# Edge arrays in DRAM with a partition's four rows as one piece, row transfers in 112 and 13 partitions, and stores on ScalarE's queue

## The edit

A chunk of an edge array in DRAM is now addressed as `(p t) f` and not as `(t p) f`: a partition's four rows lie behind each other. The map holds the new positions, by another `iota`. The edge attributes, an input, keep their order. Each transfer of edge rows becomes two, of partitions 0 to 111 and 112 to 124, with 32 in place of 16 for its semaphore. The store of the mean moves from SyncE's queue to ScalarE's in the target pass, and in the edge update the store of the queries and the load of the source features do. The stages of SyncE's lists come in another order, and in the edge update its store of rows stands 5 steps behind the load's start. The map units are dealt out otherwise: 13 are left for the start of the edge update before, 7 after.

```diff
+HEAD = 112
+def move_edges(eng, to, rows, sema):
+
+    for part in (slice(0, HEAD), slice(HEAD, TP)):
+        eng.dma_start(to[part], rows[part]).then_inc(sema, 16)
...
-                nc.gpsimd.iota(edgei[:, :], pattern=[[TP, NT]], base=0, channel_multiplier=1)
+                nc.gpsimd.iota(edgei[:, :].rearrange("p (c t) -> p c t", t=TE), pattern=[[CE, ECH], [1, TE]], base=0, channel_multiplier=TE)
...
         def edge_rows(a, c):
+            return a[ds(c * CE, CE), :].rearrange("(p t) f -> p t f", t=TE)
+
+        def edges_in_order(a, c):
             return a[ds(c * CE, CE), :].rearrange("(t p) f -> p t f", p=TP)
...
-        M_EVERY, M_FIRST, M_SCAN, M_TARGET, M_NORM, M_NODES = 6, 8, 10, 16, 19, 87
+        M_EVERY, M_FIRST, M_SCAN, M_TARGET, M_NORM, M_NODES = 5, 10, 12, 20, 23, 93
...
-                    sp.dma_start(ea[k], edge_rows(edge_attr, c)).then_inc(b_attr[k], 16)
+                    move_edges(sp, ea[k], edges_in_order(edge_attr, c), b_attr[k])
...
-                    sp.dma_start(edge_rows(xs_d, c), gx[k]).then_inc(b_xs[k], 16)
+                    move_edges(sp, edge_rows(xs_d, c), gx[k], b_xs[k])
...
-                pipelined(sp, NCH, [(0, load), (2, load_attributes, ECH), (4, keep_rows, ECH), (8, keep_features, ECH)])
+                pipelined(sp, NCH, [(8, keep_features, ECH), (0, load), (2, load_attributes, ECH), (4, keep_rows, ECH)])
...
-                    sp.dma_start(edge_rows(xd_d, there(c)), gx[c % RING]).then_inc(e_xd[c % RING], 16)
-
-                def keep_mean(c, k):
-                    sp.wait_ge(e_agg, c + 1)
-                    sp.dma_start(edge_rows(agg_d, there(c)), pair[k][:, :, 128:256]).then_inc(e_ast[k], 16)
-                pipelined(sp, ECH, [(0, load), (1, keep), (7, keep_mean)])
+                    move_edges(sp, edge_rows(xd_d, there(c)), gx[c % RING], e_xd[c % RING])
+
+                pipelined(sp, ECH, [(0, load), (1, keep)])
...
-                pipelined(act, ECH, [(1, normalize), (2, evacuate), (3, put), (0, std)])
+
+                def keep_mean(c, k):
+                    act.wait_ge(e_agg, c + 1)
+                    move_edges(act, edge_rows(agg_d, there(c)), pair[k][:, :, 128:256], e_ast[k])
+                pipelined(act, ECH, [(4, keep_mean), (1, normalize), (2, evacuate), (3, put), (0, std)])
...
-                pipelined(sp, ECH, [(0, load_features), (3, load_rows), (8, keep_rows), (12, keep_queries)])
+                    move_edges(sp, edge_rows(x1_d, c), xd[c % HX], h_keep[c % HX])
+                pipelined(sp, ECH, [(5, keep_rows), (0, load_rows)])
...
+                def keep_queries(c, k):
+                    after(act, h_put, c)
+                    act.dma_start(whole(q_d, c), qo[c % 2]).then_inc(h_qst[c % 2], 16)
+
+                def load_features(c, k):
+                    after(act, h_y, c, HF)
+                    act.dma_start(hs[c % HF], whole(hs_d, c)).then_inc(h_hs[c % HF], 16)
+                for c in range(3):
+                    load_features(c, c)
+                pipelined(act, ECH, [(2, elu_source), (2, elu_target), (10, keep_queries), (5, logs), (8, evacuate),
+                                     (6, normalize_source), (5, roots), (0, mean),
+                                     (0, lambda c, k: load_features(c + 3, k), ECH - 3), (9, put)])
...
-                    sp.dma_start(x1[k], edge_rows(x1_d, c)).then_inc(i_x1[k], 16)
+                    move_edges(sp, x1[k], edge_rows(x1_d, c), i_x1[k])
```

More of the change, by code:

```diff
@@ L456, in keep_features @@
                     sp.dma_start(whole(hs_d, c), hT[k]).then_inc(b_hs[k], 16)
-                pipelined(sp, NCH, [(0, load), (2, load_attributes, ECH), (4, keep_rows, ECH), (8, keep_features, ECH)])
+                pipelined(sp, NCH, [(8, keep_features, ECH), (0, load), (2, load_attributes, ECH), (4, keep_rows, ECH)])
                 for k in range(4):
-                    sp.wait_ge(b_xs[k], 16 * in_slot(k))
+                    sp.wait_ge(b_xs[k], 32 * in_slot(k))
                     sp.wait_ge(b_hs[k], 16 * in_slot(k))
@@ L548, in free @@
                     if c >= 4:
-                        pool.wait_ge(b_xs[k], 16 * (c // 4))
+                        pool.wait_ge(b_xs[k], 32 * (c // 4))
                 ready, transfers = fetches(pool, srci, x, gx, free, b_load)
@@ L615, in transpose @@
                     pe.wait_ge(b_norm, nth(c))
-                    pe.wait_ge(b_attr[k], loaded(c, k))
+                    pe.wait_ge(b_attr[k], loaded(c, k, 2))
                     pe.wait_ge(b_ht, nth(c, 2))
@@ L667, in target_rows @@
                     pool.wait_ge(e_norm, c - RING + 1)
-                    pool.wait_ge(e_xd[c % RING], 16 * (c // RING))
+                    pool.wait_ge(e_xd[c % RING], 32 * (c // RING))
                 for t in range(TE):
@@ L769, in keep @@
                     sp.wait_ge(e_load[c % RING], 16 * TE * (c // RING + 1))
-                    sp.dma_start(edge_rows(xd_d, there(c)), gx[c % RING]).then_inc(e_xd[c % RING], 16)
-                def keep_mean(c, k):
-                    sp.wait_ge(e_agg, c + 1)
-                    sp.dma_start(edge_rows(agg_d, there(c)), pair[k][:, :, 128:256]).then_inc(e_ast[k], 16)
-                pipelined(sp, ECH, [(0, load), (1, keep), (7, keep_mean)])
-                for k in range(4):
-                    sp.wait_ge(e_ast[k], 16 * in_slot(k))
+                    move_edges(sp, edge_rows(xd_d, there(c)), gx[c % RING], e_xd[c % RING])
+                pipelined(sp, ECH, [(0, load), (1, keep)])
                 for r in range(RING):
-                    sp.wait_ge(e_xd[r], 16 * ((ECH + RING - 1 - r) // RING))
+                    sp.wait_ge(e_xd[r], 32 * ((ECH + RING - 1 - r) // RING))
             @block.vector
@@ L829, in keep_last @@
                     if c >= 4:
-                        dve.wait_ge(e_ast[k], 16 * (c // 4))
+                        dve.wait_ge(e_ast[k], 32 * (c // 4))
                     nc.vector.scalar_tensor_tensor(pair[k][:, :, 128:256], pA[k % 2][0:TP, :].rearrange("p (t f) -> p t f", t=TE),
@@ L869, in put @@
                                          bias=bn[:, W2N:W2N + 1]).then_inc(e_put, 1)
-                pipelined(act, ECH, [(1, normalize), (2, evacuate), (3, put), (0, std)])
+                def keep_mean(c, k):
+                    act.wait_ge(e_agg, c + 1)
+                    move_edges(act, edge_rows(agg_d, there(c)), pair[k][:, :, 128:256], e_ast[k])
+                pipelined(act, ECH, [(4, keep_mean), (1, normalize), (2, evacuate), (3, put), (0, std)])
+                for k in range(4):
+                    act.wait_ge(e_ast[k], 32 * in_slot(k))
             @block.tensor
@@ L1180, in _ @@
             def _(sp):
-                def load_features(c, k):
-                    after(sp, h_y, c, HF)
-                    sp.dma_start(hs[c % HF], whole(hs_d, c)).then_inc(h_hs[c % HF], 16)
                 def load_rows(c, k):
                     after(sp, h_ns, c, HX)
-                    sp.dma_start(xs[c % HX], edge_rows(xs_d, c)).then_inc(h_xs[c % HX], 16)
+                    move_edges(sp, xs[c % HX], edge_rows(xs_d, c), h_xs[c % HX])
                     after(sp, h_nd, c, HX)
                     if c >= HX:
-                        sp.wait_ge(h_keep[c % HX], 16 * (c // HX))
-                    sp.dma_start(xd[c % HX], edge_rows(xd_d, c)).then_inc(h_xd[c % HX], 16)
+                        sp.wait_ge(h_keep[c % HX], 32 * (c // HX))
+                    move_edges(sp, xd[c % HX], edge_rows(xd_d, c), h_xd[c % HX])
                 def keep_rows(c, k):
                     after(sp, h_x1, c)
[L1195 to L1199, removed]
-                pipelined(sp, ECH, [(0, load_features), (3, load_rows), (8, keep_rows), (12, keep_queries)])
+                    move_edges(sp, edge_rows(x1_d, c), xd[c % HX], h_keep[c % HX])
+                pipelined(sp, ECH, [(5, keep_rows), (0, load_rows)])
                 for r in range(HX):
-                    sp.wait_ge(h_keep[r], 16 * ((ECH + HX - 1 - r) // HX))
-                for r in range(2):
-                    sp.wait_ge(h_qst[r], 16 * ((ECH + 1 - r) // 2))
+                    sp.wait_ge(h_keep[r], 32 * ((ECH + HX - 1 - r) // HX))
             @block.scalar
@@ L1258, in put @@
                     nc.scalar.activation(qo[c % 2], pQ[:, 0:CE], ACT.Identity, bias=cols[:, BQ:BQ + 1]).then_inc(h_put, 1)
-                pipelined(act, ECH, [(2, elu_source), (2, elu_target), (5, logs), (8, evacuate), (6, normalize_source),
-                                     (5, roots), (0, mean), (9, put)])
+                def keep_queries(c, k):
[9 more added lines that the diff above has]
+                                     (0, lambda c, k: load_features(c + 3, k), ECH - 3), (9, put)])
+                for r in range(2):
+                    act.wait_ge(h_qst[r], 16 * ((ECH + 1 - r) // 2))
             @block.tensor
@@ L1314, in add_rows @@
                     after(dve, h_tr, c)
-                    dve.wait_ge(h_xd[r], 16 * (c // HX + 1))
```

(5 more changed lines are left out.)

## The computation

```python
h = relu(layernorm(x))                                  # (100000, 128)
# layer 0: mean over incoming edges
m = elu(batchnorm(concat([h[src], edge_attr]) @ W1 + b1))
agg = segment_sum(m, dst) / max(count(dst), 1)
x = x + elu(batchnorm(concat([h, agg]) @ W2 + b2))
# layer 1: attention over edges, 8 heads of 16
h = relu(layernorm(x))
q, k, v = h @ Wq.T + bq, h @ Wk.T + bk, h @ Wv.T + bv
s = (q[dst] * k[src]).sum(head) / 4
alpha = softmax of s over the edges of each dst
x = x + segment_sum(alpha * v[src], dst) @ Wo.T + bo
```

## Baseline

| | before |
|---|---|
| median of 3 executions | 2534.59 us (2525.3 to 2546.04) |
| profiled execution | 2535.26 us, span 2533.5 us |
| busy: PE, PE weight load | 1796.4 us (71%), 1197.6 us (47%) |
| busy: VectorE, ScalarE, GpSimd | 1757.6 us (69%), 1451.2 us (57%), 1517.3 us (60%) |
| transfers | 375.69 MB in 354351 packets, 310733 of them under 2 KB |
| share of 16 engines: SyncE's queue, GpSimd's queue | 43.3%, 11.9% |

### One profiled run, no edit

One profiled execution on the slowest core, in us unless ns is written; L12 is line 12 of the kernel. 1 busy time (PEld: TensorE's weight loads), 2 busy tenths in 40 slices (PEclk: granted clock), 3 DMA queues, 4 the chain that ended last, 5 costly groups with the idle time before them and its releaser, 6 DMA issues. The chain is left out here.

```text
span 2533.5 us, 32283 instructions
## 1 busy us (share of the span) xinstructions
PE 1796.4 (71%) x8418; PEld 1197.6 (47%) x8418; DVE 1757.6 (69%) x5418; ACT 1451.2 (57%) x3165; POOL 1517.3 (60%) x1211
## 2 busy tenths in 40 slices
PE   2777777742787786888999304566556669999996
PEld 2666666610454454555666202344334435565664
DVE  6777777678765563999999403555555668989893
ACT  3777777765444444888999304556666652333331
POOL 3655665558777715776888777544444203665666
PEclk9888898865889997999999757788888878988987
DMA  5777777622455554999888405766666532333321
GB/s 161 202 214 210 219 209 220 185 66 51 136 156 153 142 126 114 218 231 229 264 261 259 115 1 97 133 143 156 147 147 149 145 121 74 89 88 90 88 78 46
DMA packets 354351, 375.69 MB, mean 148 GB/s; under 512 B 72848, under 2 KB 310733, under 8 KB 347898
## 3 DMA queue, kind: packets, MB, share of 16 engines
q1 hardware_dynamic: 274634, 321.75, 43.3%
q0 software_dynamic: 76800, 51.28, 11.9%
q10 hardware_dynamic: 2736, 0.60, 0.1%
HBM read 232.01 MB, written 141.70 MB: 148 GB/s over the span
## 5 line engine op out<-in xcount | busy, mean ns | idle before, releaser
L1149 POOL DMA_INDIRECT out_rows<-bufs,scai x200 | 265.6, 1328 | 274.0 <-ACT bufs L1413 221.9
L1175 POOL DMA_INDIRECT xa<-agg_d,lasti x200 | 247.9, 1239 | 218.7 <-PE bank L1268 166.3
L402 POOL DMA_INDIRECT bufs<-in_x,srci x200 | 242.7, 1213 | 210.9 <-issue 83.5
L423 POOL DMA_INDIRECT last_d<-edgei,scai x200 | 242.5, 1213 | 146.9 <-issue 142.7
L609 PE MATMUL bank<-hn 128*128 128x129 f32 x1568 | 239.4, 324 | 108.9 <-ACT hn L574 108.7
L427 POOL DMA_INDIRECT lasti<-last_d,srci x200 | 257.3, 1286 | 72.6 <-issue 64.4
L609 PEld LDWEIGHTS bank<-hn 128*128 128x128 f32 x1568 | 230.1, 237 | 120.1 <-ACT hn L574 119.8
L1113 PE MATMUL bank<-bufs,w2s 128*128 128x512 f32 x392 | 217.8, 638 | 27.0 <-DVE bufs L1063 25.2
L1300 PE MATMUL bank<-bufs,wqT 128*128 128x500 f32 x100 | 71.8, 808 | 152.9 <-ACT bufs L1258 152.9
L1413 ACT COPY bufs<-bank 125x512 f32<-125x512 f32 x50 | 29.3, 585 | 242.9 <-PE bank L1462 242.9
L671 POOL DMA_INDIRECT xa<-in_x,dsti x104 | 135.4, 1302 | 53.4 <-issue 29.9
(11 more groups left out here) (264 smaller groups left out, 5299.2 us busy)
## 6 DMA issues: line engine op xcount, KB each, us to landing
xa<-in_x SPq DMA_DIRECT2D x25, 1024.0 KB, 8.0
xa<-in_x SPq DMA_DIRECT2D x50, 512.0 KB, 5.9
xp<-in_x SPq DMA_DIRECT2D x24, 1024.0 KB, 8.3
xp<-in_x SPq DMA_DIRECT2D x48, 512.0 KB, 6.6
out_rows<-xa SPq DMA_DIRECT2D x48, 512.0 KB, 4.1
out_rows<-xp SPq DMA_DIRECT2D x48, 512.0 KB, 3.7
bufs<-in_edge_attr SPq DMA_DIRECT2D x50, 250.0 KB
xs_d<-bufs SPq DMA_DIRECT2D x50, 250.0 KB
```

Source lines behind the costliest of these rows:

```text
L402: nc.gpsimd.indirect_dma_start(dest[k][:, t, :], None, table[:, :], bass.IndirectOffsetOnAxis(ap=index[:, col:col + 1], axis=0)).then_inc( ...
L423: nc.gpsimd.indirect_dma_start(last_d[:, :], bass.IndirectOffsetOnAxis(ap=scai[:, col:col + 1], axis=0), edgei[:, col:col + 1], None, boun ...
L1149: nc.gpsimd.indirect_dma_start(out[:, :], bass.IndirectOffsetOnAxis(ap=scai[:, col:col + 1], axis=0), rows[k][:, t, :], None, bounds_check ...
L1175: nc.gpsimd.indirect_dma_start(ag[c % HF][:, t, :], None, agg_d[:, :], bass.IndirectOffsetOnAxis(ap=lasti[:, col:col + 1], axis=0)).then_i ...
```

## Forecast, written ahead of the run

The prediction took SyncE's blocked queue to set the first pass's pace, with engines bounding after the change; terms of 60, 30, 36 and 95 us sum to 220 us, 2535 to about 2315 us, range 2240 to 2410.

## Timing with the edit

Faster: a run takes 11.0% less time than it did.

The changed kernel takes 2257.09 us (2252.52 to 2263.19, 4 executions) against 2537.97 us before on the same chip: a ratio of 0.8899, 95% interval 0.8854 to 0.8943, or 281 us less. The forecast was 2315 us, in a range of 2240 to 2410.

What follows compares the result with a forecast made beforehand.

Steps and rivals of the forecast that it cites:

- Blocked issues set the pace, and would go away: First pass: SyncE's queue sets the pace, row store issuing in 4.95 us, feature store 4.51; blocked issues shrink until an engine paces.
- They would go away by larger pieces and by sharing the queue's work: Row transfers: pieces of 2 KB in place of 512 bytes, and SyncE's queue work shared with ScalarE, shrink the blocked issues.
- First pass 60 us: First pass over the nodes: a chunk falls from about 10 to 8.8 us, VectorE needing 8.3 us; 60 us won.
- target pass 30 us: Target pass, 310 us: mean store leaves SyncE; GpSimd's indexed transfers give a floor of 266 us; 30 us won.
- Fewer map units left over, 36 us wholly on the path: Before the edge update: GpSimd's leftover map units fall from 13 to 7; six units of four 1.51 us transfers, 36 us.
- Edge update 95 us: Edge update: a chunk falls from about 9.8 to some 8 us, times 59 iterations; 95 us won.
- ScalarE's own issues might block: Edge update, strongest contrary way: ScalarE blocks 4 us twice a chunk, 210 us longer, about 2620 us; slower by over 1%: 0.04.
- The node output pass and the last pass would keep their time: Node output pass and last pass: no change in time expected.

## Review

### Why the prediction was right, and where its reasons were wrong

**The main cause is the parting in 112 and 13 partitions.** The kernel before with that alone took 0.8941 of its time (2253.6 us), as the whole change did (0.8899, 2257.09 us); the intervals, 0.8887 to 0.8995 and 0.8854 to 0.8943, overlap, so up to about 1% for the rest of the change is not excluded. Taken out of the changed kernel, so that transfers have 125 partitions again, its absence costs some 160 us (2414.15 us, a ratio of 0.956). The forecast gave the parting no part in the gain, so that the time fell into the range is luck as far as the remedy goes: the forecast summed up what would be won once nothing blocked, and the change held a remedy for that on which it had not counted.

**How it works.** A row transfer of 125 partitions is carried by few of the 16 DMA engines at a time, those engines fall behind, and the issuing queue blocks: in the median its store of rows took 4.15 us to issue, and the feature store behind it 4.33 us. Parted, the two issues of the row store take 0.46 us each in the median. That the partition count decides is shown by parting in 62 and 63, which has as many transfers with the same pieces: it took 2726.9 us in one execution, longer than with no parting at all. The mean DMA share in the first pass was 0.72 before, 1.02 with the parting and 0.60 with 62 and 63, with issues blocked in the first and the last. The trace names no engine for a packet, but it shows how many are at work: in stretches of 1 us in which an issue blocked, the share fell to 0.34 before, which is 5.4 of 16 engines with GpSimd's own small transfers among them, and to 0.12 with 62 and 63, which is 2. The Trainium skill, "DMA: Bandwidth & Descriptors", section "Why a DMA increments its semaphore by 16 and not by 1", says that such a transfer runs on the largest number of engines up to 16 that divides its slowest dimension on both sides. By that rule 125 goes to 5 engines, 112 to 16, 13 to 13, 62 to 2 and 63 to 9. The trace agrees with 5 and with 2 by the shares above (5 of 16 is 0.31, 2 of 16 is 0.125), and so does the order of the three times: 2257.09 us in 112 and 13, 2414.15 us whole, 2726.9 us in 62 and 63. An estimate of 2900 us for 62 and 63, worked out by that rule before the run, was 170 us too high.

**Blocked issues set the pace, and would go away.** This step held: SyncE's queue was said to be what all wait for in the first pass. Afterwards a chunk of that pass takes 7.5 us on average in place of 9.4, VectorE and ScalarE are busy for 94 to 95% of it, and SyncE waits 170.2 us for ScalarE to release buffers.

**They would go away by larger pieces and by sharing the queue's work.** This step failed. The forecast put the blocking down to 512-byte pieces and to five transfers on one queue, and gave the parting no part in it. The layout alone brought 2.95% (2445.74 us), and layout, queue moves, order and map units together 4.4% (2414.15 us); beside the parting they bring nothing measurable, since the old layout put back in the changed kernel left 2253.88 us. The queue moves were not run by themselves. Engine time tells why the pieces count for little: with whole transfers 112,500 fewer packets saved 6.9 ns each, 775 of 17,552 us, and with parted ones 1.6 ns each.

**First pass 60 us, target pass 30 us.** Right in kind, too small in size: 93.6 and 48.2 us came. The forecast took 8.8 us a chunk of the first pass, a little above a floor of 8.3 us that VectorE's 407 us were said to set, but those were read from a stretch that reaches into the scan behind it. Within the pass VectorE is busy for 331.08 of 440 us, which is 7.1 us of a chunk of 9.4 us, and a chunk came down to 7.5 us. In the target pass the floor was right. GpSimd's transfers were to set it, at 266 us, and the pass now takes 278.4 us with GpSimd the last to finish: it had been idle for 70.19 us at the end of the pass, and is for 4.08 us now. What was too small is the time before, 326.6 us where the forecast had read 310 us off the bounds of a stretch. GpSimd's 800 indexed transfers ahead of the edge update are busy for 1002 us before and 1007 us after, and idle for 517.5 and 337.4 us. With the map's term below, 126 us had been forecast for this part; 174.6 us came, the distance between the first gathers at 1524.7 and 1350.1 us.

**Fewer map units left over, 36 us wholly on the path.** This term was mis-sized. Dealing the units out anew and nothing else brought 19 us (2496.03 against 2516.13 us), with the first gather 26.4 us earlier. The forecast counted the 13 and 7 units that the program puts behind the node output pass, six fewer; but from the end of the target pass on GpSimd works on units with no break over 8.2 us, so those left there count, 84 before and 80 after: four of 6.05 us, an estimate of 24 us. With the parting in place the new dealing gains nothing that can be seen. In the kernel with the parting alone, the target pass starts at 539.71 us, the units behind it at 806.75 us and the first gather at 1349.4 us; in the changed one at 550.35, 828.79 and 1350.1 us. So the changed kernel, with four units moved ahead, is 22 us later at the end of the target pass, and wins 21 us of it back behind. GpSimd has no idle time there to take them up: of its 335.2 and 337.4 us in all, 240 us are issue and 56 to 60 us lie ahead of its first transfer and at the end of the first pass.

**Edge update 95 us.** Nearly right: 534.2 us became 430.2 us, 104 us. The parts of that term were off and made up for each other: a chunk was to fall from 9.8 to 8 us in 59 iterations, which makes 106 us and not 95, and it fell from 9.4 to 7.3 us in 49 (from ScalarE's first copy of queries to its last it is 462.4 us before and 356.2 us after). ScalarE's wait of 160.6 us for the store of the queries shrank to 7.4 us. But the queue moves were not needed: with the parting alone that wait is still 46.2 us, and the stage takes 425.0 us.

**ScalarE's own issues might block.** They did not: its loads and stores took 0.33 us each in the timeline, and the stage shows no loss by them beyond the 5 us between 430.2 and 425.0.

**The node output pass and the last pass would keep their time.** They did: 419 and 417 us for the transposes of the node output pass from first to last, and 474.6 and 473.9 us from the last copy of the queries to the end.

### What to carry to other kernels

When an issuing queue spends its time in blocked issues while the mean DMA share stays well under 1 (0.72 here), look at the partition counts first: a transfer of 125 partitions, issued as 112 and 13, took 11% off this kernel, where pieces four times as long took 3%. The part that carries most of the bytes had a multiple of 16 partitions; halves of 62 and 63 made the kernel 8% slower, and no other split was run. And count what an in-order engine must do ahead of a barrier before adding up gains stage by stage: here the parting, the pieces, the queue moves and the new dealing all drew on the same idle time of GpSimd, and once the parting had taken it the others found none.

### What the runs showed of the hardware

- Four small packets cost little more than a large one: 112,500 packets fewer, at the same bytes, saved 6.9 ns of engine time each with whole transfers and 1.6 ns with parted ones, and nothing measurable of the kernel's time once transfers were parted.
- A badly spread transfer holds up those behind it on its queue: in the kernel before, the feature store, a transfer of 128 partitions, took 4.33 us to issue behind a row store of 125 in the median, and 0.38 us behind one parted in 112 and 13.
- The granted clock rose with the parting, from 0.88 to 1.00 in the first pass with the parting alone (1.00 is 2.4 GHz) and to 0.96 in the changed kernel, and the mean of the pass's 128x129 matmuls fell from 324 to 282 ns with the parting alone. How much of the gain comes through the clock no run separates.
